# Parameters of a graph layer in four loads, and five early loads each held for the one four places ahead

## The diff under test

The one load of `par` becomes four: the small rest (68 KB) ahead of load 10, the layer weights of each convolution (192 KB each) ahead of loads 12 and 15, and the merge weights (128 KB) ahead of load 18. Consumers wait for the piece that they use. Beside that, loads 4 to 8 each wait until the load four places ahead of them (0 to 4) has landed.

```diff
-    PARAMS_AT, W_SPLIT_AT, PART_AT = 16, 20, 28
+    HELD = range(4, 9)
+
+    SMALL_AT, LAYERS_AT, MERGE_AT = 10, (12, 15), 18
+    W_SPLIT_AT, PART_AT = 20, 28
...
             for i in range(BLOCKS):
-                if i == PARAMS_AT:
-                    sp.dma_start(par[:], params).then_inc(params_landed, 16)
+                if i == SMALL_AT:
+                    sp.dma_start(par[:, small:], params[:, small:]).then_inc(small_landed, 16)
+                for b in range(2):
+                    if i == LAYERS_AT[b]:
+                        cols = slice(b * LAYERS * D, (b + 1) * LAYERS * D)
+                        sp.dma_start(par[:, cols], params[:, cols]).then_inc(layers_landed[b], 16)
+                if i == MERGE_AT:
+                    sp.dma_start(par[:, w_cols:small], params[:, w_cols:small]).then_inc(merge_landed, 16)
...
+                if i in HELD:
+
+                    sp.wait_ge(raw_landed[i - HELD.start], 16)
...
-            pool.wait_ge(params_landed, 16)
+            pool.wait_ge(small_landed, 16)
...
-            act.wait_ge(params_landed, 16)
+            for b in range(2):
+                act.wait_ge(layers_landed[b], 16)
...
                 dve.wait_ge(x_res_ready, 1)
+                dve.wait_ge(merge_landed, 16)
...
-            dve.wait_ge(params_landed, 16)
+            dve.wait_ge(small_landed, 16)
```

More of the change, by code:

```diff
@@ L98, in graph_layer_kernel @@
         raw_landed = [sem(f"raw_landed{s}") for s in range(RAW)]
-        params_landed = sem("params_landed")
+        small_landed = sem("small_landed")
+        layers_landed = [sem(f"layers_landed{b}") for b in range(2)]
+        merge_landed = sem("merge_landed")
         stored = sem("stored")
```

## What the kernel has to compute

```python
def conv(x, a, eps, W, b):              # L = 3 layers
    ax = a @ x                          # 4096x4096 @ 4096x128, f32
    h = ax + (1.0 + eps[0]) * ax
    for i in range(L):
        h = relu(h @ W[i].T + b[i])
    return h

out1 = conv(x,  adj, eps1, W1, b1)
out2 = conv(x2, adj, eps2, W2, b2)      # the same adj
merged = concatenate((out1, out2), axis=1)
y = layernorm(x + merged @ Wm.T + bm)   # per row, eps 1e-5
```

## Where the time went without the edit

| what | value |
|---|---|
| time, median of 3 runs | 66.96 us (66.19 to 69.99) |
| profiled execution, its own time | 66.64 us |
| its span on the slowest core | 64.8 us (cores 63.5 to 64.8) |
| PE busy | 57.9 us (89%) |
| DVE busy / ACT busy | 43.4 us (67%) / 42.0 us (65%) |
| DMA moved | 13.49 MB, mean 208 GB/s |
| chain that ended last | PE 45%, DMA 39%, SPq 4%, DVE 4%, ACT 3% |
| load of the parameters | 580.0 KB, 12.5 us from issue to landing |
| loads of whole tiles | 384.0 KB, median 11.0 us from issue to landing |

### One profiled run, no edit

One profiled execution on the slowest core, in us unless ns is written; L12 is line 12 of the kernel. 1 busy time (PEld: TensorE's weight loads), 2 busy tenths in 40 slices (PEclk: granted clock), 3 DMA queues, 4 the chain that ended last, 5 costly groups with the idle time before them and its releaser, 6 DMA issues.

```text
span 64.8 us, 990 instructions; the slowest of 8 cores (63.5 to 64.8 us)
## 1 busy us (share of the span) xinstructions
PE 57.9 (89%) x321; PEld 47.5 (73%) x321; DVE 43.4 (67%) x123; ACT 42.0 (65%) x107; POOL 2.9 (4%) x9
## 2 busy tenths in 40 slices
PE   5969999999999999993699999999999999999600
PEld 1323388587788888880588899999999999989500
DVE  0000857297899976600999999999589739927850
ACT  5300365556998845402999999998559955586750
POOL 1010222000000000070000000000000000000000
PEclk9999999999999999999999999999999999999996
DMA  0599999999999999999999998979920000000022
GB/s 0 172 271 197 309 330 258 250 258 313 362 360 373 346 293 307 273 246 371 377 295 325 344 231 296 299 208 151 266 79 0 0 0 0 0 0 0 0 77 85
DMA packets 6772, 13.49 MB, mean 208 GB/s; under 512 B 752, under 2 KB 2544, under 8 KB 6768
## 3 DMA queue, kind: packets, MB, share of 16 engines
q1 hardware_dynamic: 6768, 13.44, 69.6%
HBM read 13.18 MB, written 0.26 MB: 207 GB/s over the span
## 4 chain that ended last, share of the span: by engine, by line
PE 45%; DMA 39%; SPq 4%; DVE 4%; ACT 3%; issue 1%
DMA raw<-in_full 39%; PE ps_ax L435 22%; PE ps_half L435 13%; SPq L167 4%; PE ps_z L474 2%; ACT hi L204 2%; PE ps_m L486 1%; ACT hi L202 1%; PE ps_z L495 1%; PE ps_z L464 1%; PE ps_z L466 1%; DVE lo L313 1%; PE ps_z L465 1%; PE ps_half L495 1%; DVE y L338 1%
## 5 line engine op out<-in xcount | busy, mean ns | idle before, releaser
L204 ACT ACTIVATE hi<-raw 128x256 fp32r<-128x256 f32 (+1 forms) x43 | 20.9, 500 | 5.4 <-DMA raw<-in_full 4.4
L313 DVE TENSOR_TENSOR lo<-raw,hi 128x256 fp32r<-128x256 f32 (+1 forms) x43 | 22.6, 539 | 1.0
L435 PE MATMUL ps_ax<-hi 128*128 128x512 f32 (+1 forms) x62 | 20.1, 374 | 1.8 <-ACT hi L204 1.7
L202 ACT ACTIVATE hi<-raw 128x256 fp32r<-128x256 f32 x30 | 12.4, 413 | 10.0 <-DMA raw<-in_full 9.7
L435 PE MATMUL ps_ax<-hi,lo 128*128 128x512 f32 (+1 forms) x62 | 18.7, 351 | 0.0
L435 PE MATMUL ps_ax<-lo,hi 128*128 128x512 f32 (+1 forms) x62 | 18.5, 348 | 0.0
L308 DVE TENSOR_TENSOR lo<-raw,hi 128x256 fp32r<-128x256 f32 x31 | 13.1, 421 | 7.0 <-ACT hi L202 6.8
L435 PEld LDWEIGHTS ps_ax<-hi 128*128 128x128 f32 x62 | 11.7, 193 | 5.2 <-ACT hi L204 2.8
L435 PEld LDWEIGHTS ps_ax<-hi,lo 128*128 128x128 f32 x62 | 12.0, 193 | 1.7
L435 PEld LDWEIGHTS ps_ax<-lo,hi 128*128 128x128 f32 x62 | 11.7, 189 | 1.5
L435 PE MATMUL ps_half<-lo,hi 128*128 128x256 f32 x24 | 6.8, 283 | 0.0
(11 more groups left out here) (59 smaller groups left out, 44.7 us busy)
## 6 DMA issues: line engine op xcount, KB each, us to landing
raw<-in_full SPq DMA_DIRECT2D x20, 384.0 KB, 11.0
raw<-in_first SPq DMA_DIRECT2D x12, 256.0 KB, 8.2
raw<-in_second SPq DMA_DIRECT2D x12, 128.0 KB, 4.0
par<-in_params SPq DMA_DIRECT2D x1, 580.0 KB, 12.5
out<-y_out SPq DMA_DIRECT2D x2, 128.0 KB, 1.7
```

The costliest lines, as they stand in the source:

```text
L202: nc.scalar.activation(hi[:, s, X0:A0], raw[:, r, X0:A0], ACT.Copy).then_inc(x_hi_ready, 1)
L204: nc.scalar.activation(hi[:, s, cols], raw[:, r, cols], ACT.Copy).then_inc(hi_ready, 1)
L313: nc.vector.tensor_tensor(lo[:, s, cols], raw[:, r, cols], hi[:, s, cols].bitcast(F32), ALU.subtract).then_inc(lo_ready, 1)
L435: return nc.tensor.matmul(dst, x_part[:, s, x], adj_part[:, s, cols], start=start, stop=stop, skip_group_check=reopened)
```

## A guess before measuring

The prediction took the chain of waits through tile 16's load to bound the kernel. From 66.6 us, less 0.9 us for the parameters and three terms near zero, it gave 65.8 us, 8 times in 10 between 64.7 and 67.1 us.

## Timing with the edit

Run time went up by 1.5%.

The changed kernel took 67.81 us (median of 4 runs, 67.13 to 68.28) beside 67.18 us of the kernel before. The ratio is 1.015, with a 95% interval of 1.0085 to 1.021: it became slower by about 1 us. Disturbed executions (here two of the changed kernel's four; the other two took 67.13 and 67.46 us) count in the medians and are left out of the ratios, here and in the experiments, so a ratio can differ from that of its medians. The forecast was 65.8 us.

The account below looks back on a forecast made before the run.

Parts of the forecast that it names:

- Three further terms are near zero: Merge weights ahead of tile 18, three more SyncE issues, and the hold landing tiles 0 to 3 sooner: each near zero.
- way to the other side: Hold keeps too few loads under way, DMA engines run dry 4 to 12 us, landings slip 1.5 us: 68.0 us.
- The step on the parameters: At tile 16, 128 KB fewer ahead of it and tile 15 later: 0.9 us of TensorE's stall gone.
- the middle of two sizes: Gain at tile 16: 1.4 us if it follows tile 15 at one-tile pace, 0.47 us if served by bytes; 0.9 taken.
- as long as later loads keep up: Condition that the end moves by what TensorE's restart at tile 16 moves, provided loads after it keep up.
- The stall of 1.67 us: TensorE standing still before tile 16, behind the parameters' 580 KB; 1.67 us was the most to be had there.
- Three more issues and smaller pieces: On SyncE, three more issues of some 0.4 us from splitting the parameter load, put near zero.

## Looking back

### Why the prediction was wrong

**The main cause.** Loads 4 to 8, each held until the load four places ahead had landed, made the kernel slower: with the hold alone it took 67.65 us beside 66.31 us, 1.021 times as long (1.016 to 1.027), and with the four parameter loads alone 66.26 us, 0.999 times (0.995 to 1.003). The whole change came out at 1.015 (1.0085 to 1.021). The hold leaves some 3 loads under way at 8 us where there were 8. In the ten microseconds from 12 to 22 us each core then moves 282 to 307 GB/s in place of 329 to 342; two kernels without the hold, measured beside it, moved 314 to 336. The last whole tile is taken by ScalarE 0.8 us later (33.2 us in place of 32.4 us, median of the 8 cores, hold alone), TensorE's first-half products start 0.8 us later (36.6 in place of 35.8 us), and all behind them takes as long in both kernels (25.7 to 26.2 us to the last operation, on every core), so the end moves by as much: the two profiled executions took 67.45 and 66.64 us. The cost falls when the hold is loosened: held four places ahead, loads 4 to 8, it is 1.021; four places ahead, but only loads 4 and 5, 1.007 (1.001 to 1.012); six places ahead, loads 6 to 8, 1.000 (0.995 to 1.006). The last two are not clear of each other.

**What the hold does to the landings.** A load is spread over 16 DMA engines, and they finish far apart. The trace has each engine's report; first and last of the 16, medians of the 8 cores, in us:

```
load        before           hold alone
4         8.5 to 11.6       8.5 to 11.1
5         9.7 to 13.1      10.4 to 12.0
6        10.8 to 14.4      11.9 to 13.1
7        12.4 to 15.4      13.2 to 14.7
8        13.9 to 16.4      14.6 to 16.5
```

Before the change the fastest engine is done with load 5 1.2 us after load 4, with the hold 1.9 us after it; with the hold, load 5 is issued only when the slowest engine has finished load 1. The hold does what it seems meant for, as loads 4 to 7 land 0.5 to 1.3 us sooner, but from load 5 on the first engine is done 0.7 to 1.1 us later, and by load 8 the lead is gone. That this is how the hold lowers the rate from 12 to 22 us is not shown, and a wait on a landing is not bad in itself: six places ahead it cost nothing. The Trainium skill, in "DMA: Bandwidth & Descriptors", "Why a DMA increments its semaphore by 16 and not by 1", says that the engines finish independently and that only the full 16 means that all data has landed. The trace agrees that they finish apart: in the table up to 3.6 us lie between the first report and the last (load 6, before).

**The step that failed: "Three further terms are near zero", the hold among them.** The prediction priced the hold as a small gain in the first loads that tile 16 would take back. Alone it measured 1.3 us of loss (67.65 less 66.31), and what TensorE gains at the start is not merely waited for at tile 16: every tile from 15 to 19 is taken 0.8 to 1.3 us later (hold alone). The count of loads under way could have been had from the trace of the kernel before: SyncE has issued 11 of them by 8 us, with three landed or just landing. The prediction's way to the other side named the thing, too few loads under way and 68.0 us, but it had the DMA engines run dry between 4 and 12 us. There the rates are equal (262 with the hold alone against 258 GB/s, means of the 8 cores) and the engines stay busy (share 0.93 to 0.99). The loss comes after, so that its 68.0 us came near the 67.81 us measured is in part luck.

**The step on the parameters, 0.9 us of gain.** The prediction let tile 15 come later and tile 16 sooner, and took the middle of two sizes for the gain. It was right on the first, near on the second and wrong on the sum. Tile 15 was to come 1.67 us later, and with the four loads alone it came 1.6 us later (26.9 for 25.3 us); tile 16 came 0.3 us sooner (28.2 for 28.6 us), below the 0.47 to 1.4 us given. But the condition in it, "as long as later loads keep up", did not hold: the bytes ahead of tile 19 are the same in both kernels, so tile 19 was taken at 32.4 us in both, and the first-half products started at 35.8 us in both. The gain at tile 16 was given back at tile 19. Three sizes were off beside that. The stall of 1.67 us was that of the slowest core, and one other had its like; on the other six TensorE waited 0.3 to 0.9 us for ScalarE in the whole stretch from 8 to 47 us. Three more issues and smaller pieces were put near zero, but four pieces all ahead of load 16 took 1.007 times as long as the one load there (1.004 to 1.011); at their own places they took 0.999 times. What in the pieces costs, and where the places give it back, is not shown. And 66.6 less 0.9 us is 65.7 and not 65.8 us, which changes nothing.

**What is still open.** Why the rate stays low after the queue is full again. By 16 us the kernel with the hold alone and the kernel before have issued as many loads, and the DMA engines are nearly always busy in both (share 0.97 to 1.01 on core 5), but a packet of 3,072 bytes takes longer: from 12 to 22 us 161 ns with the hold alone and 147 ns before, most of all from 18 to 20 us, 156 and 134 ns (means of all cores). What makes the packets slower was not tried. That the hold causes it is shown; how it does is not.

### What to carry to other kernels

In this kernel a stream that the DMA bounds was not sped up by holding loads back: what was gained for the first tiles (tile 6 was taken 1.2 us sooner) was paid for by the last (tile 19, 0.8 us later), and the last one sets when the engines behind it can run on. If loads must be held, count how many stay under way: here six of 384 KB cost nothing that could be measured, four cost 2%. When bytes are moved from one place of a queue to another, ask for the first load ahead of which the sum of bytes is unchanged: here nothing was gained from that one on.

### What was unexpected of the hardware

A short thinning of the queue, from 4 to about 14 us, lowered the rate from 12 to 22 us by 12% (334 to 293 GB/s; 296 with the hold alone), with the DMA share near 1 all along (0.95 to 1.00 in that stretch): the share says how long packets were under way, not how fast they went.

In the changed kernel VectorE's subtraction of two SBUF operands took 1.51 to 1.55 us in place of 0.42 us on the seven cores where GpSimd's addition of 1.29 to 1.62 us had started up to 0.4 us before it. On all seven it ended 0.28 or 0.29 us after the addition, however long that took, so it seems to have waited rather than run slowly. When the addition was moved from 18 us to 26 or 27 us, the subtraction at 18 us took 0.42 us again and one beside the addition became long on five cores. The Trainium skill, in "SBUF — State Buffer", "SBUF: two separate sides", says that the pair of ports that these two engines share is an exclusive lock, which an operation of VectorE with two SBUF inputs needs while GpSimd reads SBUF. The trace agrees: on core 5 17.86 + 1.43 = 19.29 us is the end of the addition, and the subtraction ended at 18.06 + 1.51 = 19.57 us.
